# Edge scatters spread over later tiles, one-hot groups begun at the sixth z tile, source one-hots made by GpSimd

### Which function is being tuned?

```python
xn = _layernorm(x)                                   # x is 1250 x 1024
# graph layer: 20000 edges src -> dst, here as a dense matrix of edge counts (adj)
deg = segment_sum(ones_like(edge_dst), edge_dst, N)
agg = segment_sum(h[edge_src], edge_dst, N)
h   = relu(xn @ W_self0 + (agg * deg_inv) @ W_neigh0 + b0)
out = h @ W_self1 + (agg1 * deg_inv) @ W_neigh1 + b1
x = x + out + mix(xn)          # mix: linear attention: k, v, q, layernorm, then Wo
x = x + moe(layernorm(x))      # 8 experts, top 2, then a layernorm
```

### What does the change do?

Of the 157 scatters the last k/v phase issues 60 instead of 80, the q stage 13 instead of 39, the ten wo tiles 60 (six each), and 24 come after the wo stage; the table load and the memset of adj follow them. The first five z tiles carry no groups; z tiles 5 to 9 carry four pairs each, self chunks 0 to 6 six pairs each and chunk 7 two. The z stage is unrolled instead of looped. The source one-hots move from VectorE's program to GpSimd's, where the stores of the self chunks (selfT) stand between them. One semaphore is dropped.

```diff
+Z_FIRST = 5
+Z_PAIRS = 4
+S_PAIRS = 6
-KV_PLACED = 8 * T
-Q_PLACED = 3 * (T + 3)
-WO_PLACED = 6
+KV_PLACED = 6 * T
+Q_PLACED = T + 3
+WO_PLACED = 6 * T
...
         def self_pairs(o):
-            return Z_PAIRS * T + (PAIRS - Z_PAIRS * T) * o // KC
+            return min(PAIRS, Z_PAIRS * (T - Z_FIRST) + S_PAIRS * o)
...
-            pool.memset(adj[:], 0.0).then_inc(S["zeros_made"], 1)
...
-                if c < T - 3:
-                    wo_place(c)
-                if c == T - 3:
-                    table_load()
-            with pool.Fori(0, KC // 2) as i:
-                for j in range(2):
-                    pool.wait_ge(S["s_biased"], 2 * i + j + 1)
-                    pool.dma_start(selfT[:, ds(2 * i + j, 1), :].rearrange("p a d -> p (a d)"), s0[:, j, :])\
-                        .then_inc(S[f"s_out{j}"], 16)
+                n = KV_PLACED + Q_PLACED + WO_PLACED // T * c
+                for k in range(n, n + WO_PLACED // T):
+                    place(k)
+            for k in range(KV_PLACED + Q_PLACED + WO_PLACED, PLACED):
+                place(k)
+            table_load()
+            pool.memset(adj[:], 0.0).then_inc(S["zeros_made"], 1)
+            pool.wait_ge(S["table_in"], 16)
+            pool.wait_ge(S["wo_x"], T)
+
+            def source_one_hots(pair):
+                for h in range(2):
+                    if pair > 1:
+                        pool.wait_ge(S["grp_ready"], 2 * pair + h - 3)
+                    for t in range(TG):
+                        at = 2 * TG * pair + TG * h + t
+                        m = pool.tensor_scalar(src_1h[:, 2 * (pair % 2) + h, t, :], iota_d[:, 0:P],
+                                               edges[:, at:at + 1, 0], None, ALU.is_equal)
+                    m.then_inc(S["src_1h_made"], 1)
+
+            for pair in range(self_pairs(0)):
+                source_one_hots(pair)
+
+            for o in range(KC):
+                for pair in range(self_pairs(o), self_pairs(o + 1)):
+                    source_one_hots(pair)
+                pool.wait_ge(S["s_biased"], o + 1)
+                pool.dma_start(selfT[:, o, :], s0[:, o % 2, :]).then_inc(S[f"s_out{o % 2}"], 16)
...
             def group(pair, par, h):
                 pe.wait_ge(S["onehot"], 2 * pair + h + 1)
+                pe.wait_ge(S["src_1h_made"], 2 * pair + h + 1)
...
-                    if pos not in (2, 6):
-                        group(Z_PAIRS * c + q // 2, (j + q // 2) % 2, q % 2)
-                        q += 1
+                    if c >= Z_FIRST:
+                        group(Z_PAIRS * (c - Z_FIRST) + pos // 2, pos // 2 % 2, pos % 2)
...
-                        if 3 * KC * (g - first + 1) <= (3 * k + n_pass + 1) * (last - first):
+                        if g < last and KC * (g - first + 1) * 3 <= (3 * k + n_pass + 1) * 2 * S_PAIRS:
                             group(g // 2, g // 2 % 2, g % 2)
...
             def one_hots(pair, par):
-                        dve.tensor_scalar(src_1h[:, 2 * par + h, t, :], iota_d[:, 0:P], edges[:, at, 0], None,
-                                          ALU.is_equal)
                         m = dve.tensor_scalar(dst_1h[:, 2 * par + h, t, :], iota_d[:], edges[:, at, 1], None,
                                               ALU.is_equal)
...
             def z_body(c, j, conv):
-                if isinstance(c, int) and c == 1:
+                if c == Z_FIRST:
+                    dve.wait_ge(S["table_in"], 16)
+                    dve.wait_ge(S["wo_x"], T)
+                    dve.wait_ge(S["zeros_made"], 4)
```

More of the change, by code:

```diff
@@ L50 @@
 SPP = GROUPS * TG
-Z_PAIRS = 3
+Z_FIRST = 5
+Z_PAIRS = 4
+S_PAIRS = 6
 ROWS = P * SPP
@@ L59 @@
 PLACED = -(-E // P)
-KV_PLACED = 8 * T
-Q_PLACED = 3 * (T + 3)
-WO_PLACED = 6
-assert KV_PLACED + Q_PLACED + WO_PLACED * (T - 3) >= PLACED > KV_PLACED + Q_PLACED
+KV_PLACED = 6 * T
+Q_PLACED = T + 3
+WO_PLACED = 6 * T
 SW = 256.0
@@ L67 @@
 COLS = [(0, 512), (512, 512), (1024, N - 1024)]
-assert GROUPS <= P and Z_PAIRS * T < PAIRS
+assert GROUPS <= P and Z_PAIRS * (T - Z_FIRST) + S_PAIRS * KC >= PAIRS
 PLAIN = list(range(KC))
@@ L303, in program @@
             o_ready o_stat o_var o_rstd o_normed lnT_ready lnT_f lnT_hi lnT_lo wo_ready wo_biased wo_x
-            zp_ready z_hi z_lo onehot grp_ready grp_copied grp_added deg_ready dinv_made dcol_ready
+            zp_ready z_hi z_lo onehot src_1h_made grp_ready grp_copied grp_added deg_ready dinv_made
             s_ready s_biased s_out0 s_out1 s_in0 s_in1 a_ready a_scaled a_sum h_hi h_lo f_s f_g
@@ L579, in wo_load @@
                 pool.dma_start(xin[:, j, :], x_t[:, c, :]).then_inc(S[f"xin_in{j}"], 16)
[L581 to L585, removed]
             def table_load():
@@ L965, in z_body @@
                 b = 4 - 4 * j
-                q = 0
                 for pos in range(KC):
@@ L970, in z_body @@
                         m.then_inc(S["zp_ready"], 1)
-                    if pos not in (2, 6):
-                        group(Z_PAIRS * c + q // 2, (j + q // 2) % 2, q % 2)
-                        q += 1
-            chunk_loop(pe, z_body)
+                    if c >= Z_FIRST:
+                        group(Z_PAIRS * (c - Z_FIRST) + pos // 2, pos // 2 % 2, pos % 2)
+            steps_of(pe, z_body)
             pe.wait_ge(S["w_lo"], 8 * 8)
@@ L1042, in _ @@
                               start=True, stop=True)
-            m.then_inc(S["dcol_ready"], 1)
+            m.then_inc(S["deg_ready"], 1)
             with pe.Fori(1, KC // 2) as i:
@@ L1308, in z_body @@
             def z_body(c, j, conv):
-                copy_pair(Z_PAIRS * c, j)
+                if c >= Z_FIRST:
+                    copy_pair(Z_PAIRS * (c - Z_FIRST), 0)
                 if conv is not None and j == 0:
                     convert(7, conv, False)
-                copy_pair(Z_PAIRS * c + 1, 1 - j)
+                if c >= Z_FIRST:
+                    copy_pair(Z_PAIRS * (c - Z_FIRST) + 1, 1)
+                    copy_pair(Z_PAIRS * (c - Z_FIRST) + 2, 0)
                 act.wait_ge(S["zp_ready"], c + 1)
@@ L1316, in z_body @@
                                scale=1.0 / SW).then_inc(S["z_hi"], 1)
-                copy_pair(Z_PAIRS * c + 2, j)
-            chunk_loop(act, z_body)
+                if c >= Z_FIRST:
+                    copy_pair(Z_PAIRS * (c - Z_FIRST) + 3, 1)
+            steps_of(act, z_body)
             for o in range(KC):
-                for pair in range(self_pairs(o), self_pairs(o + 1) - 1):
+                full = self_pairs(o + 1) - self_pairs(o) == S_PAIRS
+                for pair in range(self_pairs(o), self_pairs(o + 1) - (1 if full else 0)):
                     copy_pair(pair, pair % 2)
@@ L1330, in _ @@
                                bias=colv[:, 0, o:o + 1]).then_inc(S["s_biased"], 1)
-                copy_pair(self_pairs(o + 1) - 1, (self_pairs(o + 1) - 1) % 2)
+                if full:
+                    copy_pair(self_pairs(o + 1) - 1, (self_pairs(o + 1) - 1) % 2)
                 if o % 2 == 0:
@@ L1787, in _ @@
                 wo_body(2 * i + 1, 1, i - 1)
-            dve.wait_ge(S["table_in"], 16)
-            dve.wait_ge(S["wo_x"], T)
             def one_hots(pair, par):
@@ L1827, in z_body @@
                 for q in range(Z_PAIRS):
-                    pair = Z_PAIRS * c + q
-                    one_hots(pair, (j + q) % 2)
-                    if q == 1 and not (isinstance(c, int) and c == 0):
+                    pair = Z_PAIRS * (c - Z_FIRST) + q
+                    if c >= Z_FIRST:
+                        one_hots(pair, q % 2)
+                    if q == 1 and c > 0:
                         z_low(c - 1, 1 - j)
[L1832 to L1835, removed]
+                    if c >= Z_FIRST and pair > 1:
+                        add_pair(pair - 2, q % 2)
                 if conv is not None and j == 0:
                     convert(7, conv)
-            chunk_loop(dve, z_body)
+            steps_of(dve, z_body)
             for o in range(KC):
@@ L1842, in _ @@
                     one_hots(pair, pair % 2)
-                    if pair == Z_PAIRS * T + 1:
+                    if pair == Z_PAIRS * (T - Z_FIRST) + 1:
                         z_low(T - 1, 1)
@@ L1870, in _ @@
                 h_chunk(2 * i + 1, i, 1)
-            dve.wait_ge(S["dcol_ready"], 1)
+            dve.wait_ge(S["deg_ready"], 2)
             dve.tensor_scalar(dinv_col[:], ps[:, 7, 0:T], 1.0 / SX, None, ALU.mult)
```

### What does the profiler show before the change?

The page is one execution under the profiler, slowest core; times in us unless marked ns, Lnnn a source line. Parts: engine busy times, 40 slices in busy tenths (PEclk is TensorE's granted clock), DMA queues, the critical chain, the costliest instruction groups (busy, mean ns, idle before and its releaser), DMA issues. The chain is left out here.

```text
span 1918.1 us, 29575 instructions
## 1 busy us (share of the span) xinstructions
PE 1734.7 (90%) x10116; PEld 957.1 (50%) x10116; DVE 1096.9 (57%) x2063; ACT 595.2 (31%) x816; POOL 500.0 (26%) x512
## 2 busy tenths in 40 slices
PE   7999999999999999999989999999939999999800
PEld 3454444444455544555545544444437766667500
DVE  6767868654576335676653312344447667776365
ACT  4432323222265301333221111001025556555311
POOL 2221121278645572000000000222221111111066
PEclk9999999999999999999999999999959999999955
DMA  5210101201110144111221111133168888888554
GB/s 226 81 55 23 45 23 45 78 23 44 45 44 22 36 147 131 44 44 63 85 76 54 60 44 44 66 125 105 55 263 286 302 307 310 300 302 304 213 180 146
DMA packets 68619, 232.38 MB, mean 121 GB/s; under 512 B 12352, under 2 KB 12608, under 8 KB 68544
## 3 DMA queue, kind: packets, MB, share of 16 engines
q1 hardware_dynamic: 39600, 141.80, 20.9%
q0 software_dynamic: 28944, 89.59, 13.4%
HBM read 187.02 MB, written 44.34 MB: 121 GB/s over the span
## 5 line engine op out<-in xcount | busy, mean ns | idle before, releaser
L755 PE MATMUL ps<-wslot,act_hi 128*128 128x512 f16 x1280 | 487.4, 381 | 4.3 <-DVE wslot L1442 1.8
L756 PE MATMUL ps<-wslot,act_hi 128*128 128x512 f16 x1280 | 487.2, 381 | 0.0
L757 PE MATMUL ps<-wslot,act_lo 128*128 128x512 f16 x1280 | 487.1, 381 | 0.0
L757 PEld LDWEIGHTS ps<-wslot,act_lo 128*128 128x128 f16 (+1 forms) x1280 | 125.7, 98 | 152.4 <-issue 2.5
L755 PEld LDWEIGHTS ps<-wslot,act_hi 128*128 128x128 f16 (+1 forms) x1280 | 125.7, 98 | 143.8 <-issue 5.1
L756 PEld LDWEIGHTS ps<-wslot,act_hi 128*128 128x128 f16 (+1 forms) x1280 | 125.7, 98 | 138.6 <-issue 1.9
L2022 DVE SCALAR_TENSOR_TENSOR wslot<-stage,wslot 128x1024 f16<-128x1024 f32 x128 | 152.9, 1223 | 52.9 <-ACT wslot L1398 52.4
L524 POOL DMA_INDIRECT bucket_rows<-pay,idx x157 | 166.6, 1061 | 49.6 <-issue 45.0
L1146 PE MATMUL ps<-xT_hi,wslot 128*128 128x256 f16 x544 | 149.0, 274 | 0.0
L1147 PE MATMUL ps<-xT_lo,wslot 128*128 128x256 f16 x544 | 149.0, 274 | 0.0
L1148 PE MATMUL ps<-xT_hi,wslot 128*128 128x256 f16 x544 | 148.9, 274 | 0.0
(11 more groups left out here) (299 smaller groups left out, 2915.8 us busy)
## 6 DMA issues: line engine op xcount, KB each, us to landing
stage<-in_weights SPq DMA_DIRECT2D x208, 512.0 KB, 4.9
moe_rows<-yo POOLq DMA_DIRECT2D x34, 512.0 KB
b_bc<-in_b SPq DMA_DIRECT2D x17, 512.0 KB, 6.3
xin<-in_x SPq DMA_DIRECT2D x10, 512.0 KB, 5.9
xin<-in_x POOLq DMA_DIRECT2D x10, 512.0 KB, 4.8
mixed<-mo POOLq DMA_DIRECT2D x10, 512.0 KB, 5.1
xm<-mixed POOLq DMA_DIRECT2D x10, 512.0 KB, 4.4
y<-yb POOLq DMA_DIRECT2D x10, 512.0 KB, 4.2
```

Source lines behind the costliest of these rows:

```text
L755: pe.matmul(ps[:, b, :], lh, w_at(s, pos, 0, 0, 512), start=(pos == 0), stop=False)
L756: pe.matmul(ps[:, b, :], lh, w_at(s, pos, 1, 0, 512), start=False, stop=False)
L757: m = pe.matmul(ps[:, b, :], ll, w_at(s, pos, 0, 0, 512), start=False, stop=(pos == KC - 1))
```

### What were the times without the change?

| what | value |
|---|---|
| median of 3 runs | 1922.55 us |
| the profiled execution, its own time | 1919.62 us |
| the span of its trace | 1918.1 us |
| TensorE matmul busy | 1734.7 us (90%) |
| VectorE busy | 1096.9 us (57%) |
| ScalarE busy | 595.2 us (31%) |
| GpSimd busy | 500.0 us (26%) |
| 157 scatters on GpSimd (L524) | 166.6 us, 1061 ns each, 0.3 us between them |
| memset of adj on GpSimd (L570) | 10.8 us |
| the z stage's first matmul starts | 738.6 us |
| a matmul of 512 columns is issued every | 0.216 us at full clock, 0.43 us at half |
| one z tile without groups is 48 of them | 10.4 us |
| TensorE's wait for mo in the wo stage (L755) | 3.3 us in 2 waits |
| granted TensorE clock, 740 to 760 us | 0.91 |

### Did it help?

Slower: a run takes 0.84% more time than it did.

The changed kernel takes 1938.76 us, the median of 4 runs (1936.52 to 1940.98); the kernel before took 1923.03 us beside it. The ratio is 1.0084, with a 95% interval of 1.0072 to 1.0096: slower by 14 to 18 us. The profiled execution took 1940.98 us, with a span of 1939.5 us.

The account below looks back on a forecast made before the run. TensorE was taken to bound the stretch, so only its waits count: -26 us removed, +23 for the late table, +18 at chunk boundaries, +15 us in sum; predicted 1937 us, range 1922 to 1954 us.

Parts of the forecast that it names:

- TensorE bounds the stretch: From 738.6 us to the end of the self chunks TensorE is full but for its waits, so only its waits count.
- What goes: TensorE's waits for first group (4.5 us), last adj additions (4.9), mo (3.3), most of k_lo, qn, plus half clock: roughly 26 us.
- The late table: Before TensorE's first group: GpSimd's scatters and memset end near 809 us, wanted near 788: about 21 us wait, 1.8 us half clock.
- The store ahead of the one-hots: Self chunk boundaries: GpSimd stores chunk o before one-hots of o+1; 2 us lost in seven chunks, 14 us, some 4 half clock.
- VectorE's relief is worth nothing: Moving source one-hots off VectorE gains nothing, as TensorE does not wait for VectorE in between.
- The way to the other side: Late table costs only some 12 us, chunk boundaries hide nearly all their 2 us, kernel near 1915 us; faster by over 0.2%: 0.09.

### Why was the prediction right, and where it was off?

The main cause of the slowdown of 15.7 us: by the two traces, which lie 21.4 us apart, the change takes some 28 us of waits and half clock off TensorE and puts some 50 us of new ones on it by GpSimd's work. The first new cost is a single wait of 21.2 us for the edge table and the memset behind its load. The second is 23.2 us of waits in the self chunks, because GpSimd makes no source one-hot of the next chunk before it has issued the store of the last: 16.8 us in seven waits at the boundaries, and 6.4 us in four waits behind them, where GpSimd has no lead left. With the store moved behind two pairs of one-hots the changed kernel took 1921.2 us instead of 1938.8; with the scatters put back it took 1925.6; with both 1904.2.

Point by point:

- **TensorE bounds the stretch.** Right. From 738.6 us on it had stood still before only ahead of the first group (4.5 us) and for the last additions to adj (4.9 us), and what came or went is its waits and the half clock behind them, but for some 2 us.
- **What goes: about 26 us.** The prediction counted on losing the old waits for the table, for the last additions, for k_lo, qn and mo. Right, a little more. The z stage starts 15.2 us earlier (the waits for k_lo, qn and mo were 11.7 us), the degree sums begin 7.0 us sooner after the last chunk, and the old 4.5 us wait at the first group with its 1.8 us of half clock is gone: 28.5 us.
- **The late table: about 21 us, and 1.8 us of half clock.** Right: 21.2 us and 2.5 us. It had GpSimd's memset end near 809 us and TensorE want its first group near 788 us; both came 11 to 13 us earlier, 796.4 and 776.7, since the stages ahead end sooner for both engines. That the two shifts nearly cancel was not argued, so the size of the wait is in part luck. Some 8 of the 21.2 us are the memset of adj, which stands between the table load and the first one-hot. With the scatters put back the wait was nil, and the waits for k_lo and qn came back with 4.8 and 3.5 us.
- **The store ahead of the one-hots: 2 us at each of seven boundaries, 14 us, and 4 us of half clock.** Right in kind, too small in size, and this is the term that was off. The seven intervals from chunk 0 to chunk 7 take 30.3 us more; 16.5 more groups of 0.21 us are 3.5 us of it, so 26.8 us are loss. Two things were missed. A one-hot on GpSimd takes 0.60 us and not the 0.3 us that was guessed, so a boundary costs 2.4 to 2.5 us, 16.8 us in all. (The parts that were listed, 1.30, 0.66, 0.53 and two of 0.3 us, make 3.1 us and not the 3.3 us that was written, so they gave 1.8 us for a boundary.) And after a boundary GpSimd has no lead: a second wait of 1.4 to 1.7 us stands in four of the chunks, 6.4 us in all, where VectorE converts weights and one of GpSimd's one-hots takes up to 2.65 us. The 4 us of half clock did not come: the clock fell once, for 3.4 us from 898.5 us on, which costs 1.7 us. Some 2 us of the 26.8 are not accounted for.
- **VectorE's relief is worth nothing.** Not right for the changed kernel. In the kernel before TensorE never waited for it in the middle of the stretch. With the changed placing, six pairs in a chunk, it is late: with the source one-hots back on VectorE the kernel took 1930.4 us, with 8.5 us of waits in the chunks. With them on GpSimd and the store moved it took 1921.2 us and the waits were 5.6 us, of which 5.3 stand right behind VectorE's destination one-hots while the source one-hots had been there for over 4 us. So at that density the relief is worth some 9 us once GpSimd isn't held up.
- **The way to the other side.** For a faster kernel it asked for a table late by 12 us and boundaries that hide their 2 us. Neither came. But with the store moved behind two pairs of one-hots, and nothing else, the kernel stood level with the one before (1921.2 against 1922.2 us).

The sum. Forecast: -26 +23 +18 = +15 us. By the traces: -28.5 +23.7 +26.8 = +22.0 us, and the spans differ by 21.4 us. The medians differ by 15.7 us, since the two profiled executions lie at opposite ends of their spreads. So the median of 1938.8 us lies closer to the forecast of 1937 us than its terms deserve, and that closeness is luck: the boundary term was too small by 9 us, and the two traces differ by 6 us more than the medians.

The second wait in detail, in self chunk 7 of the changed kernel:

```profile
993.55 2.35 DVE L1458 SCALAR_TENSOR_TENSOR wslot<-stage,wslot 128x1024 f16<-128x1024 f32 x2
993.63 2.65 POOL L608 TENSOR_SCALAR src_1h<-iota_d,edges 128x128 f16<-128x128 f16 x1
...
996.27 0.59 POOL L608 TENSOR_SCALAR src_1h<-iota_d,edges 128x128 f16<-128x128 f16 x1
...
996.96 0.38 PE L967 MATMUL ps<-dst_1h,src_1h 128*128 128x256 f16 x2 [1.66 <-issue]
```

The group needs both of these source one-hots. Its matmul starts 0.10 us after the second one ends, while its destination one-hots had been there for 7.2 us. In all four second waits it is the same, so GpSimd came last, also where the profile names VectorE. Of the 256 one-hots 7 last over 1 us, and they lie beside the six pairs of conversions of this stretch, none elsewhere.

The Trainium skill, GPSIMD Engine Reference, section Specifications, says that GpSimd's interfaces to SBUF are shared with VectorE, with contention where a VectorE instruction has two SBUF inputs or runs in a 2-port mode. The weight conversion (wslot from stage and wslot) has two such inputs, and the trace agrees: one one-hot of 0.60 us lasts 2.65 us beside two conversions. That the conversions stretch the one-hots is read from this overlap; no run took them away. With the store moved they stretch one-hots as well (up to 2.38 us in the chunks), but there GpSimd is 4 us ahead and TensorE doesn't wait for it.

### What carries over to other kernels?

Before work moves to an engine that has idle time, list what already stands in its program and in what order it waits: an in-order engine that waits for the end of stage n can't prepare the start of stage n+1, however idle it is. Let it run as far ahead as its buffers allow before it takes a wait on the consumer's last result. And work that is thinned out to relieve one stage has to end somewhere: follow its last piece to whoever needs it, and weigh the new wait there against the old ones (here 23.7 us of wait and half clock against 8.9 us by which the z stage starts earlier). Check which of two producers came last by their times: a releaser that the profile names can be the wrong one.

### What did the runs show of the hardware?

- A 128x128 float16 comparison with a scalar for each partition takes 602 ns on GpSimd in the median and 249 ns on VectorE, 2.4 times as long, though a memset of the same 128 columns took GpSimd 0.2 us and an affine select 0.3 us. The Trainium skill, GPSIMD Engine Reference, section Performance versus the Vector engine, has 1.96 for a two-input addition of 2048 columns; here, with one input and 128 columns, the ratio is larger.
- The same one-hot was stretched to 2.65 us, more than four times, beside two weight conversions of VectorE that together took 2.35 us. On VectorE, in its own program with the conversions, no one-hot lasted 1 us.
- How long TensorE runs at 1.2 GHz after a wait did not grow with the wait: 3.4 us after one of 4.5 us (before), 5.0 us after one of 21.2 us (changed), 2.9 us after one of 22.5 us (store moved). The seven waits of 2.4 to 2.5 us brought one fall alone: the granted clock was 0.81 from 896 to 900 us, 0.76 from 900 to 904 us, and 1.00 in the rest of the self chunks.
